# One head's scores at a time in the first attention, with the small jobs beside them cut in quarters

**Trace summary.** One profiled execution on the slowest core, in us unless ns is written; L12 is line 12 of the kernel. 1 busy time (PEld: TensorE's weight loads), 2 busy tenths in 40 slices (PEclk: granted clock), 3 DMA queues, 4 the chain that ended last, 5 costly groups with the idle time before them and its releaser, 6 DMA issues.

```text
span 2685.5 us, 29959 instructions; the slowest of 8 cores (2611.5 to 2685.5 us)
## 1 busy us (share of the span) xinstructions
PE 1697.4 (63%) x9144; PEld 726.3 (27%) x9144; DVE 1381.5 (51%) x1945; ACT 1181.6 (44%) x1797; POOL 296.5 (11%) x310
## 2 busy tenths in 40 slices
PE   4455566665666784596773677776776625878740
PEld 1112221121222233154552331111112222355420
DVE  3444436775677777233334845454555883333334
ACT  1433338986888832011110248787884311111100
POOL 1000010000000000511111200000001415011123
PEclk9566678898888895798996897788888857998975
DMA  9300044994000000449998431011110004399977
GB/s 247 97 0 1 0 70 52 110 110 55 12 5 1 1 1 32 180 152 330 324 319 229 143 78 48 32 48 55 48 48 1 1 32 157 116 315 331 319 267 256
DMA packets 84363, 310.31 MB, mean 116 GB/s; under 512 B 10096, under 2 KB 12656, under 8 KB 71218
## 3 DMA queue, kind: packets, MB, share of 16 engines
q0 software_dynamic: 36976, 181.85, 27.0%
q1 hardware_dynamic: 47234, 126.55, 13.8%
HBM read 257.80 MB, written 104.40 MB: 135 GB/s over the span
## 4 chain that ended last, share of the span: by engine, by line
PE 41%; DVE 15%; DMA 15%; issue 15%; ACT 11%; another core or an unknown queue 2%; POOL 1%; ACTq 0%; DVEq 0%; SPq 0%; POOLq 0%
DMA arA<-xs 9%; PE psB L717 7%; PE psA L754 4%; ACT arC L1180 4%; PE psA L840 3%; PE psB L1004 3%; PE psB L854 3%; DMA arD<-ys,posu 3%; PE psA L915 2%; PE psB L813 2%; PE psB L754 2%; DVE arD L1607 2%; PE psA L799 2%; DMA ys<-arA 2%
## 5 line engine op out<-in xcount | busy, mean ns | idle before, releaser
L1180 ACT ACTIVATE arC<-psA 128x1024 bf16<-128x1024 f32 (+1 forms) x320 | 277.3, 896 | 78.6 <-PE psA L983 61.1
L1607 DVE TENSOR_TENSOR arD<-arC,arA 128x1024 bf16<-128x1024 bf16 (+1 forms) x320 | 192.8, 611 | 220.9 <-ACT arC L1180 189.2
L1135 ACT ACTIVATE arA<-psA,b1all 128x256 bf16<-128x256 f32 x184 | 77.4, 471 | 425.4 <-PE psA L840 425.3
L754 PE MATMUL psA<-arA 64*128 64x512 bf16 x684 | 178.5, 433 | 120.5 <-ACT arD L1106 120.5
L1004 PE MATMUL psB<-arD,arC 128*128 128x512 bf16 (+3 forms) x640 | 199.7, 398 | 60.7 <-DVE arD L1607 58.0
L1503 DVE COPY arA<-psB 128x1024 f32<-128x1024 f32 x92 | 112.7, 1225 | 225.4 <-PE psB L854 212.2
L1106 ACT ACTIVATE arD<-psA 128x1024 bf16<-128x1024 f32 x171 | 175.1, 1024 | 100.6 <-PE psA L754 77.7
L717 PE MATMUL psB<-xnT,arC 128*128 128x512 bf16 x768 | 192.0, 398 | 35.1 <-DMA arC<-w_inT_t 35.1
L1356 DVE TENSOR_REDUCE Sa<-xn_tok 128x1 f32<-128x1024 f32 x128 | 156.0, 1219 | 87.6 <-ACT xn_tok L1112 87.6
L983 PE MATMUL psA<-arA,arC 64*128 64x512 bf16 (+3 forms) x640 | 129.1, 398 | 62.0 <-ACT arC L1180 59.7
L1356 DVE TENSOR_REDUCE Sa<-arC 128x1 f32<-128x1024 f32 x128 | 155.0, 1211 | 18.9 <-ACT arC L1112 18.9
(11 more groups left out here) (301 smaller groups left out, 2930.0 us busy)
## 6 DMA issues: line engine op xcount, KB each, us to landing
ys<-arA SPq DMA_DIRECT2D x92, 512.0 KB
arA<-xs SPq DMA_DIRECT2D x46, 512.0 KB
w_b<-W_t POOLq DMA_DIRECT2D x2, 8192.0 KB, 125.7
xs<-arC SPq DMA_DIRECT2D x1, 11776.0 KB, 54.3
stream<-x SPq DMA_DIRECT2D x16, 512.0 KB, 22.1
arA<-tbl SPq DMA_DIRECT2D x8, 1024.0 KB, 5.7
out<-stream SPq DMA_DIRECT2D x16, 512.0 KB, 3.8
arC<-w_inT_t POOLq DMA_DIRECT2D x24, 256.0 KB, 6.6
```

What stands on the lines that cost most here:

```text
L754: mm = e.matmul(abank(2 * v + h)[:, ts(mc, 512)], qkb[hs, p % 2, 0, ts(qt)], qkb[hs, p % 2, 1, ts(2 * half + mc, 512)], start=True, stop=True)
L1180: e.activation(ering[:, r % 3, :, a:512], sbank(n)[:, :, a:512], AF.Exp, bias=-CSTAB, scale=0.125).then_inc(sm["b_exp"], 1)
L1607: e.tensor_tensor(pring[:, r % 4, :, a:512], ering[:, r % 3, :, a:512], ebv(g, x0, 512 - a), Alu.mult).then_inc(sm["b_mul"], 1)
```

**Timings so far.**

- median of 3 runs: 2705.22 us (2690.77 to 2706.34)
- profiled execution, its own time: 2687.05 us
- span of the slowest core (core 1) in it: 2685.5 us
- one pair of heads, from its sums (L1362) at 446.31 to the next at 518.61 and 590.64: 72.3 and 72.0 us
- last sums of the attention (L1362): 973.4 us
- ScalarE, 128x1024 exponentials: L1106 and L1112, mean: 1024 and 1016 ns
- VectorE, sum over 1024 keys (L1356), mean: 1.22 us
- score matmuls at granted clock 1.0, start of one key chunk to the next, both heads side by side: 674.79 to 675.02 us
- ScalarE, start of the exponential of head 0 in three units at granted clock 1.0: 673.11, 675.50, 677.49 us (a projection lies before the second)
- casts of the expert weights issued: 443.29 to 444.91 us

**Computes.**

```python
x_proj = (x @ w_in.T + b_in).reshape(b, l, h, -1)      # h = 16 heads of 64
q, k, v = jnp.split(x_proj, 3, axis=-1)
att = jnp.einsum('blhd,bmhd->blmh', q, k) * scale
att = jax.nn.softmax(att, axis=2)
opt = jnp.einsum('blmh,blhd->blhd', att, v).reshape(b, l, d)
return opt @ w_out.T + b_out
...
x = x + _L0_attn_a_ref(_layernorm(x, axis=-1), ...)
```

**Modification.** The scores of a unit are made head by head: for each head a wait for its own place (the exponential three before it), its two key chunks, and its signal. Behind each head comes a quarter of a projection (2 of its 8 matmuls, so that one projection spreads over an even and the odd unit behind it) or half of an output part (4 of 8). Ratio and spread stay whole, behind both heads. The list of jobs has the projections one unit later, in odd units from 9 on, which is when VectorE takes them. ScalarE gets an explicit wait for its own exponential of two before.

```diff
--- before.py
+++ after.py
@@ -293,8 +293,8 @@
             return [("ratio", p - 1, 0)]
         if p >= 1 and 4 <= w < 8:
             return [("spread", p - 1, w - 4)]
-        if p < 7 and w >= 8 and w % 2 == 0:
-            return [("proj", p + 1, (w - 8) // 2)]
+        if p < 7 and w >= 9 and w % 2 == 1:
+            return [("proj", p + 1, (w - 9) // 2)]
         if p == 7 and w >= 8:
             return [("out", 7, w - 8)]
         return []
@@ -705,15 +705,17 @@
                      ).then_inc(sm["p_stat"], 1)
 
     def tensor_attn_a(e):
-        def job(kind, p, i):
+        def job(kind, p, i, part=(0, 8)):
+
             k = A_INDEX[(kind, p, i)]
             ps = pjbank(k)
-            if k >= 2:
+            if k >= 2 and part[0] == 0:
                 e.wait_ge(sm["a_pj"], k - 1)
             if kind == "proj":
                 j, lsub = 3 * p + i // 4, i % 4
-                e.wait_ge(sm["d_win"][j % 6], (j // 6 + 1) * 16)
-                for kk in range(8):
+                if part[0] == 0:
+                    e.wait_ge(sm["d_win"][j % 6], (j // 6 + 1) * 16)
+                for kk in range(*part):
                     mm = e.matmul(ps, wring[:, j % 6, kk, :],
                                   xnT[:, kk, ts(lsub, 512)],
                                   start=(kk == 0), stop=(kk == 7))
@@ -728,12 +730,14 @@
                                   RhT[:, p % 2, :], start=True, stop=True)
             else:
                 lt, dc = i // 2, i % 2
-                for pp in range(7):
+                for pp in range(part[0], min(part[1], 7)):
                     e.matmul(ps, vT[:, pp, ts(lt)], woa[:, pp, ts(dc, 512)],
                              start=(pp == 0), stop=False)
-                mm = e.matmul(ps, ones1[:], boutR[0:1, ts(dc, 512)],
-                              start=False, stop=True)
-            mm.then_inc(sm["a_pjm"], 1)
+                if part[1] == 8:
+                    mm = e.matmul(ps, ones1[:], boutR[0:1, ts(dc, 512)],
+                                  start=False, stop=True)
+            if part[1] == 8:
+                mm.then_inc(sm["a_pjm"], 1)
 
         e.wait_ge(sm["ln_copy"], 16)
         e.wait_ge(sm["p_tbl"], 4)
@@ -746,19 +750,26 @@
             p, qt, half = v // 32, v // 2 % 16, v % 2
             if v % 32 == 0:
                 e.wait_ge(sm["a_pj"], A_INDEX[("proj", p, 7)] + 1)
-            if v >= 1:
-                e.wait_ge(sm["a_exp"], 2 * v - 1)
-            for mc in range(2):
-                for h in range(2):
-                    hs = slice(64 * h, 64 * h + 64)
+            jobs = a_jobs(v)
+            for h in range(2):
+                hs = slice(64 * h, 64 * h + 64)
+
+                if 2 * v + h >= 3:
+                    e.wait_ge(sm["a_exp"], 2 * v + h - 2)
+                for mc in range(2):
                     mm = e.matmul(abank(2 * v + h)[:, ts(mc, 512)],
                                   qkb[hs, p % 2, 0, ts(qt)],
                                   qkb[hs, p % 2, 1, ts(2 * half + mc, 512)],
                                   start=True, stop=True)
-                    if mc == 1:
-                        mm.then_inc(sm["a_qk"], 1)
-            for kind, p, i in a_jobs(v):
-                job(kind, p, i)
+                mm.then_inc(sm["a_qk"], 1)
+                if p < 7 and v % 32 >= 8:
+
+                    q = 2 * (v % 2) + h
+                    job("proj", p + 1, (v % 32 - 8) // 2, (2 * q, 2 * q + 2))
+                elif jobs and jobs[0][0] == "out":
+                    job(*jobs[0], (4 * h, 4 * h + 4))
+            if jobs and jobs[0][0] in ("ratio", "spread"):
+                job(*jobs[0])
         for kind, p, i in A_TAIL:
             job(kind, p, i)
 
@@ -1103,6 +1114,9 @@
             if u % 64 == 0 and p >= 2:
                 e.wait_ge(sm["a_ratio"], p - 1)
             if h == 0:
+                if v >= 1:
+
+                    e.wait_ge(sm["a_exp"], 2 * v - 1)
                 e.activation(escr, abank(u), AF.Exp, bias=-CSTAB, scale=0.125,
                              accum_out=Sa[:, p % 2, col:col + 1]
                              ).then_inc(sm["a_exp"], 1)
```

**Estimate beforehand.** ScalarE's exponentials were taken to set the first attention's pace except where TensorE is late. Units without projection -22, projection units -13, output units +15, longer load wait +12: -8 us, giving 2697 us, range 2675 to 2722.

**Effect.** The kernel now needs 9.1% more time.

The changed kernel takes 2953.48 us (median of 4 runs, 2949.5 to 2963.81), beside 2697.99 us for the kernel before in the same comparison: 1.0912 times as long, 95% interval 1.0828 to 1.0996. Its profiled execution has a span of 2952.6 us on core 1, 267.1 us more than before.

The account below looks back on a forecast made before the run.

Parts of the forecast that it names:

- the price of a projection unit: First attention, units with projections: 8 pitches and four changes of shape make 2.14 us, bound by TensorE, against 2.22 before.
- a dearer change of shape: Projection units: 0.15 us a change instead of 0.1 makes 2.34 us, no gain, kernel near 2725 us; no separate chance given.
- The gain of 0.08 us a unit: First attention, 168 projection units: each gains 0.08 us, 13 us in all.
- More work for TensorE: First attention: heads no longer side by side, so a unit's scores cost about 0.43 us more; each shape change about 0.1.
- Units without projection: First attention, 64 units: ScalarE's 0.34 us wait for scores is hidden, about 0.35 us gained each, 22 us in all.
- Output units: 24 units of the first attention: 0.43 us of scores and two more changes, about 3.1 us against 2.47; 15 us lost.
- The wait for the weight load: Fourth pair, TensorE's 16.6 us wait: the load comes no earlier by the gain, so some 12 us become longer wait.

**Why the prediction was wrong.**

The forecast was 2697 us, no change within 1%, with a range of 2675 to 2722; the kernel took 2953.48 us.

**The main cause: TensorE's granted clock stayed at 0.50 through the projection units of all seven pairs that have them.** These 168 units took 3.86 us instead of 2.22, and a pair 108.4 us instead of 72. That alone is about 276 us (168 x 1.64), more than the 254 us by which the attention ended later on core 1, since units without projection and the wait for a weight load gave a part back. In the kernel before, the clock also fell in the eight units without projection at the start of each pair, but the first whole projection, 8 matmuls over 128 rows in a row, was followed by a rise: in the first pair that projection took 3.59 us and the next one 1.90. The change cut this run into quarters of two matmuls with one head's scores, on 64 rows, between them, and the clock no longer rose. Leaving only the first projection of each pair whole put the kernel at 2696.93 us, 1.0056 times the kernel before (interval 1.0005 to 1.0107).

**The step that failed** is the price of a projection unit: "8 pitches and four changes, 2.14 us". The sum took a pitch of 0.215 us, which is that of clock 1.0, for granted, although the trace showed 0.50 in the units just before and so showed that the clock moves in this loop. At 0.50 the same eight pitches of 0.427 us and four changes of 0.11 us make 3.86 us, which is what the units took. A busier TensorE was silently taken to have at least the clock that it had before. The way to a slower kernel that the forecast did name, a dearer change of shape (0.15 us instead of 0.1), was not it: a change took about 0.11 us.

**The price itself was right at the upper level.** With 16 extra full matmuls ahead of each pair's projections the quartered order held 1.00 to the end of the pair on the slowest core, and a unit took 2.14 us. So the order is not slow; it does not reach the clock that it can hold. (The forecast quotes a pitch of 0.23 us and sums with 0.215; with 0.23 the unit would be about 2.25 us and gain nothing.) The gain of 0.08 us a unit did not come even so: the 2.22 us of before is an average that includes the slow first projection, and at 1.00 two units of the kernel before took 4.33 us, 2.17 each. With only the first projection left whole a pair took 68.7 us, which leaves (68.7 - 8 x 1.92) / 24 = 2.22 us a unit.

**Which part of the change does it.** Neither half alone has the full effect. With the jobs whole again and the heads still apart the clock rose in every pair (69.3 to 70.8 us a pair away from the load wait). With the heads side by side again and the jobs still in quarters it rose in some stretches and not in others (82.9 to 103.6 us a pair); part of that time is the order's own, as its unit took 2.66 us even at 1.00. With both changed it stayed down through the projection units of every pair; in the last pair, where the jobs come four matmuls at a time between one head's scores, it rose. The scores' half-filled rows have their part in it: 16 extra matmuls of 64 rows in a row, ahead of each pair's projections, were not followed by a rise (2982.62 us), 16 of 128 rows were (2738.72 us). With the scores made over all 128 rows the clock did not fall even in the units without projection, and a pair took 61.4 us; where it had fallen, in a wait of 43.1 us, it rose again behind quartered projections (two matmuls in 1.06 us, 4 us later in 0.59). That run also has no changes of shape between scores and projections, so the share of the changes in the quartered order is not separated, and why the chip grants which level is not shown.

**More work for TensorE is not the loss.** It has 0.43 us more of scores and more changes a unit, but at clock 1.0 a unit of 2.14 us is no longer than the 2.17 us of before.

**The other terms of the sum held, nearly.**
- Units without projection, said to gain about 0.35 us each: they take 1.92 us (two exponentials) instead of 2.36, so 0.44 us, with the clock still at 0.50.
- Output units, said to cost about 3.1 us: 3.11 us at clock 1.0 (scores at 1159.62 and 1162.73 us). The last pair took 94.7 us instead of 79.2, the 15 us of the forecast, but in part by luck: its units without projection gained 3.5 us, and some 2.7 us of the loss are first output units still at 0.50 (on a core where the clock rose earlier the pair took 92.0 us).
- The wait for the weight load, said to grow by what was gained ahead of it: the changed kernel gained nothing and the wait disappeared, but where a variant gained, it did grow: from 16.6 to 43.1 us with the scores over all rows. With the first projection left whole, an ordinary pair gained 1.5 to 3.5 us on core 2, the pair with the wait lost 6.4, and the output pair 15.3; together 3.9 us, which is why that variant ends where the kernel before does.

On this clock the page "TensorE: Matmul & The Clock Gate" of the Trainium skill says, in its part "Part 1: The HAM clock gate", that a hardware monitor sets the clock by how busy TensorE has lately been. Here the trace does not agree if busy is read from the profile: TensorE was busy for 88.00 of 88.00 us at 0.50 in the changed kernel, and for 32.76 of 48.00 us at 1.00 in the kernel before. The page "TensorEngine Tiling (Array Packing)", in "Key Properties", says that a change of tiling mode drains TensorE; the trace agrees in that each change costs time, about 0.11 us for one between 64-row scores and 128-row jobs at 0.50 (1.93 us a head less four pitches of 0.427, over two) and 0.105 us at 1.00 (1.07 us less four of 0.215).

**What to carry to other kernels.**

Before a long run of full matmuls is cut up to fill gaps elsewhere, look at the granted clock just ahead of it: if it is at the lower level there, that run may be what is followed by the rise, and every matmul behind it has twice the price (here 0.427 us instead of 0.215) if the rise fails to come. Price a TensorE-bound stretch at both levels, and give the lower one a chance of its own. Where small jobs are to be spread, try keeping the first one whole: here that brought 2953.48 us down to 2696.93.

**What the runs showed of the hardware.**

- Two matmuls of 64 rows on different halves of the array run side by side: in the kernel before, those of the two heads start 0.01 us apart (674.79 and 674.80). One head alone leaves half of the rows unused, and the profile still counts TensorE as busy (88.00 of 88.00 us). The burst over half of the rows lasted 7.03 us with no rise behind it, the burst over all rows 5.78 us with a rise within it.
- The two levels are sticky in this loop: the same quartered order ran at 0.50 through the projection units of whole pairs (3.86 us a unit) and, behind a single whole projection, at 1.00 to the end of them (window of 40 us at 1.00).
- Scores over all 128 rows, with quartered projections between them, were followed by a rise from 0.50 to 1.00; scores over 64 rows in the same places were not.
- With the scores always ready ScalarE's two exponentials take 1.92 us a unit (a pair of 32 units took 61.4 us with the scores over all rows), and not the 1.99 us of the kernel before.
